# A decoder's first queries made in halves of positions, beside the convolution

**Profile.** How to read it: one execution, slowest core, us unless ns; L and a number is a source line. 1 busy time by engine, 2 the same in 40 slices (tenths; PEclk the granted TensorE clock), 3 DMA queues, 4 the chain that set the end, 5 groups by cost and what they waited for, 6 DMA issues and landing times. The chain is left out here.

```text
span 332.4 us, 9044 instructions; the slowest of 8 cores (328.0 to 332.4 us)
## 1 busy us (share of the span) xinstructions
PE 285.9 (86%) x3003; PEld 137.4 (41%) x3003; DVE 219.5 (66%) x449; ACT 213.8 (64%) x363; POOL 85.2 (26%) x157
## 2 busy tenths in 40 slices
PE   7748887879969999999989899988998887989874
PEld 2315766544633343333334333323535343554343
DVE  0266665359988889887867997799323889237332
ACT  1253954366448878878886787877886365643744
POOL 5005817415660103010002252235000114004100
PEclk9996999799999999999999999999999997999999
DMA  6999232222032222000000000000000000000001
GB/s 148 296 279 306 99 103 93 107 100 102 0 102 79 108 103 106 8 3 0 2 2 2 5 0 2 2 2 1 3 2 2 0 3 1 2 0 4 2 1 32
DMA packets 6812, 18.39 MB, mean 55 GB/s; under 512 B 928, under 2 KB 3056, under 8 KB 6768
## 3 DMA queue, kind: packets, MB, share of 16 engines
q1 hardware_dynamic: 6272, 17.65, 16.1%
q10 hardware_dynamic: 496, 0.16, 0.2%
HBM read 15.91 MB, written 1.90 MB: 54 GB/s over the span
## 5 line engine op out<-in xcount | busy, mean ns | idle before, releaser
L1244 DVE TENSOR_REDUCE mpart<-slot 128x2 f32<-128x802 f32 x128 | 122.1, 989 | 18.5 <-PE slot L1011 16.6
L1193 ACT ACTIVATE pT<-slot 128x1024 f32<-128x1024 f32 (+1 forms) x78 | 78.1, 1023 | 14.4 <-PE slot L1023 13.6
L1011 PE MATMUL slot<-Kst,Qu 64*128 64x401 f16 x256 | 43.5, 336 | 8.2 <-ACT pT L1193 4.5
L1040 PE MATMUL acc<-pT,v 128*9 128x256 f32 (+1 forms) x624 | 47.9, 381 | 0.0
L1023 PE MATMUL slot<-Qs,Kst 64*128 64x256 bf16 (+1 forms) x416 | 40.9, 273 | 2.7 <-DVE mpart L1244 1.4
L1011 PEld LDWEIGHTS slot<-Kst,Qu 64*128 64x128 bf16 x256 | 13.9, 93 | 39.6 <-issue 37.6
L1193 ACT ACTIVATE kU<-slot 128x1024 f32<-128x1024 f32 (+1 forms) x26 | 26.6, 1024 | 3.4 <-PE slot L1023 2.9
L1023 PEld LDWEIGHTS slot<-Qs,Kst 64*128 64x128 f16 (+1 forms) x416 | 14.6, 95 | 29.3 <-issue 26.5
L1919 DVE TENSOR_REDUCE c_nmax<-lring 128x2 f32<-128x256 f32 (+1 forms) x32 | 15.8, 546 | 5.1 <-PE lring L1594 5.0
L1799 ACT ACTIVATE Kst<-lring 128x256 f32<-128x256 f32 (+1 forms) x32 | 13.8, 490 | 5.5 <-PE lring L1594 5.5
L168 POOL TENSOR_TENSOR kn<-kU,krs 128x512 f32<-128x512 f32 (+1 forms) x8 | 8.3, 1032 | 34.3 <-DVE tscale L500 22.0
(11 more groups left out here) (377 smaller groups left out, 493.8 us busy)
## 6 DMA issues: line engine op xcount, KB each, us to landing
Kst<-kscr SPq DMA_DIRECT2D x32, 200.1 KB
xnat<-in_x_rows_dram SPq DMA_DIRECT2D x4, 512.0 KB, 12.7
xcols<-in_x_cols_dram SPq DMA_DIRECT2D x4, 512.0 KB, 18.2
ctxT<-in_ctx_cols_dram SPq DMA_DIRECT2D x2, 800.5 KB, 10.6
kscr<-khl SPq DMA_DIRECT2D x4, 400.2 KB
wt<-in_weights_dram SPq DMA_DIRECT2D x1, 576.0 KB, 18.0
cm<-in_const_mats_dram SPq DMA_DIRECT2D x1, 512.0 KB, 17.8
wp<-in_wp_dram SPq DMA_DIRECT2D x2, 256.0 KB, 6.4
```

The source lines that it names most:

```text
L1011: ins = mm(slot("PAIR", n)[:, o, 0:UCOL], Qu[b][64 * o:64 * o + 64, 2 * q + i, P * half:P * half + P], keys.Kst[b][64 * o:64 * o + 64, 2 * ...
L1040: ins = mm(acc[32 * i:32 * i + HD + 1, 0:L], keys.v9[b][0:r, kt, 4 * q + i, :], pT[s % PBUF][0:r, i % 2, L * (i // 2):L * (i // 2) + L], s ...
L1193: activation(pT[s % PBUF][0:r, :, :], slot("SCORES", s)[0:r, :, :], ACT.Exp).then_inc(exp_done, 1)
L1244: v.tensor_reduce(mpart[gr % 2][:, half, 2 * i:2 * i + 2, c], slot("PAIR", n)[:, :, 0:UCOL], AX.X, ALU.max)\
```

**Old kernel.**

- median of 3 runs: 331.81 us
- the profiled execution: 334.7 us, span of its slowest core 332.4 us
- TensorE (PE) busy: 285.9 us, 86%
- VectorE (DVE) busy: 219.5 us, 66%
- ScalarE (ACT) busy: 213.8 us, 64%
- GpSimd (POOL) busy: 85.2 us, 26%
- L1244, maxima of pairs: 128 of 989 ns, 122.1 us
- L1193, exponentials: 104 of 1.02 us
- first maximum: 74.5 us after the start

**Computes.**

```python
x = x + _L0_attn_ref(_layernorm(x), ...)            # gated causal Toeplitz convolution
x = x + _L0_xattn_ref(_layernorm(x), ctx_1024, ...) # cross attention
...                                                 # fp4 feed-forward, recurrence, 2nd cross attention, feed-forward

def _L0_attn_ref(x, ...):
    u = silu(xn @ Wu.T + bu); v = silu(xn @ Wv.T + bv)     # xn: x by its RMS
    o = u * toeplitz_causal(v)
    return o @ Wo.T + bo + x

def _L0_xattn_ref(x_query, x_context, ...):                # 16 heads of 8, 1601 context positions
    q = layernorm(x_query @ Wq); k = layernorm(context @ Wk); v = context @ Wv
    return softmax(q * sqrt(8) @ k.T) @ v @ Wp + bp
```

**Patch.** Positions are split in halves of 128. The gate, the output product and the addition to x are done for the first half of both rows in the middle of the first stage, and for the second half at its end. The queries of row 0's first 128 tokens are made in the first stage, up to the splitting. In the first group the pairs go by half of the queries first (8 pairs of half 0, then 8 of half 1), and half 1's query chain stands among them. `FILL` is rearranged; the down quantiser moves from ahead of the stage to steps 20 to 24 on VectorE and to step 25 on GpSimd.

```diff
 # stage_first, TensorE
-                    if m == 11:
+                    if m == 12:
                         gates()
                     if m >= LAGV and (m - LAGV) % 2 == 0:
                         convolve((m - LAGV) // 2)
+                    if m == 14:
+                        out_of(0, 2)
+                first_queries()
                 convolve(NV - 2)
+                first_variance()
                 pe.wait_ge(v_biased, NB - 1)
                 keys.values(pe, 0, pk[:, 0, :])
-                pe.wait_ge(gated, 2)
                 convolve(NV - 1)
-                out_of(0, 2)
+                pe.wait_ge(q_from_psum, 3)
+                out_of(1, 4)
+                pe.wait_ge(q_steps, 2)
+                nc.tensor.matmul(pv[:, 1, 0, 0:P], qa, g.bmat[:, :], start=True, stop=True).then_inc(q_products, 1)
                 pe.wait_ge(v_biased, NB)
                 keys.values(pe, 1, pk[:, 1, :])
-                out_of(1, 4)
+                def first_queries():
+                    pe.wait_ge(x_added, 1)
+                    nc.tensor.matmul(pu[:, 1, 0:P], cm[:, C_CENTER, :], g.xT[:, 0:P], start=True, stop=True).then_inc(q_products, 1)
+                    nc.tensor.matmul(pu[:, 0, 0:P], g.wqc[:, :], g.xT[:, 0:P], start=True, stop=True).then_inc(q_products, 1)
 # stage_first, ScalarE
-                    if n == 4:
+                    if n == 3:
                         act.wait_ge(xn_tr, 1)
...
-                    if n == 5:
+                    if n == 4:
                         act.wait_ge(u_mm, 1)
...
+                    if n == NV - 2:
+                        act.wait_ge(q_products, 1)
+                        nc.scalar.activation(xsq, pu[:, 1, 0:P], ACT.Square, scale=LN_EPS ** 0.5).then_inc(q_from_psum, 1)
...
                 act.preload_act_table_set(LN_EXP)
+                act.wait_ge(q_products, 3)
+                nc.scalar.activation(root, pv[:, 0, 0, 0:P], ACT.Ln, bias=g.eps[:, 4:5]).then_inc(q_from_psum, 1)
 # stage_first, VectorE
+                    if m == 10:
+                        gate(0, NV // 2)
+                    if m == 13:
+                        add_to_x(0)
...
-                gate(0, NV - 1)
                 gate(1, NV)
-                add_to_x(0)
+                dve.wait_ge(q_from_psum, 5)
+                v.tensor_tensor(qa, qa, root, ALU.mult).then_inc(q_steps, 1)
...
                 add_to_x(1)
+                v.tensor_copy(part(0), whole).then_inc(q_steps, 1)
+                v.tensor_tensor(left, whole, part(0), ALU.subtract).then_inc(q_steps, 1)
+                v.tensor_copy(part(1), left).then_inc(q_steps, 1)
+                v.tensor_tensor(part(2), left, part(1), ALU.subtract).then_inc(q_steps, 1)
+                v.tensor_copy(tile[:, :, 32:64], tile[:, :, 0:32]).then_inc(q_steps, 1)
 # stage_cross
-DOWN_AT = KT + 1
+DOWN_STEPS = {20: (0,), 21: (1, 2), 22: (3,), 23: (4,), 24: (5,)}
+DOWN_AT = 25
 def pair_parts(n):
     group, u = divmod(n, PAIRS)
-    return group, u // 8, u // 4 % 2, u % 4
+    return (group, u // 4 % 2, u // 8, u % 4) if group == 0 else (group, u // 8, u // 4 % 2, u % 4)
 FILL = [
-    (-1, ("CENTRE", 0)), (-1, ("QMM", 0)), (-1, ("QVAR", 0)), (-1, ("VAL", 2)), (-1, ("KEY", 4)), (-1, ("QNAT", 0)),
-    (-1, ("VAR", 4)), (-1, ("STACK", 0)), (-1, ("KEY", 5)), (0, ("VAL", 3)), (0, ("STACK", 1)), (1, ("KEY", 6)),
-    (2, ("VAR", 5)), (4, ("VAR", 6)), (5, ("VAL", 4)), (6, ("KEY", 7)), (8, ("VAL", 5)), (9, ("VAL", 6)), (10, ("STACK", 2)),
-    (11, ("VAR", 7)), (12, ("VAL", 7)), (12, ("STACK", 3)), (13, ("FOLD", 0)), (15, ("FOLD", 1)), (18, ("CENTRE", 1)), (30, ("QMM", 1)), (33, ("QVAR", 1)),
-    (35, ("QNAT", 1))]
+    (-1, ("STACKH", 0)), (-1, ("CENTRE", 0)), (-1, ("QMM", 0)), (-1, ("VAL", 2)), (0, ("QVAR", 0)), (0, ("KEY", 4)),
+    (1, ("QNAT", 0)), (1, ("VAR", 4)), (2, ("KEY", 5)), (3, ("STACKH", 1)), (3, ("VAL", 3)), (4, ("VAR", 5)), (5, ("STACK", 1)),
+    (5, ("KEY", 6)), (6, ("VAR", 6)), (7, ("VAL", 4)), (7, ("FOLD", 0)), (8, ("KEY", 7)), (8, ("FOLD", 1)), (9, ("VAL", 5)), (10, ("STACK", 2)),
+    (10, ("VAL", 6)), (11, ("VAR", 7)), (12, ("VAL", 7)), (12, ("STACK", 3)), (18, ("CENTRE", 1)),
+    (30, ("QMM", 1)), (33, ("QVAR", 1)), (35, ("QNAT", 1))]
-                for k in range(QSTEPS):
-                    late.weights.quantise_down(dve, late.quantizer, k)
-                dve.wait_ge(queries.zeroed, 1)
+                v.memset(acc[:, 0:L], 0.0).then_inc(acc_zeroed, 1)
                 for step in range(first, last):
...
+                    for k in DOWN_STEPS.get(step, ()):
+                        late.weights.quantise_down(dve, late.quantizer, k)
```

More of the change, by code:

```diff
@@ L206, in take_values, with stage_first @@
                     src[0:r, 0:P * m].rearrange("p (t h e) -> p t h e", h=HEADS, e=HD)).then_inc(self.v9_in, 1)
-def stage_first(nc, g, a, keys, queries, weights, quantizer):
+def stage_first(nc, g, a, keys, queries, weights, quantizer, late):
     with ExitStack() as ctx:
@@ L240, in stage_first @@
         cols_in, nat_in = ([sem(f"{t}_in{n}") for n in range(NG)] for t in ("cols", "nat"))
[L241 to L243 removed]
+        prod, prod_in, bmat_a, toep_in, zeroed = (sem(n) for n in ("prod", "prod_in", "bmat_a", "toep_in", "zeroed"))
+        stats, small, roots, normed, xn_tr, xn_in = (
+            sem(n) for n in ("stats", "small", "roots", "normed", "xn_tr", "xn_in"))
         v_mm, v_biased, v_in, conv_mm, u_mm, u_in, gated, out_mm, x_added = (
@@ L247, in stage_first @@
         SMALL = 16 * 5
-        EDGE = 8 * (VT - 4)
-        tokens = lambda t, part: t.rearrange("p (n t) -> p n t", n=B)[:, :, slice(0, EDGE) if part == 0 else slice(EDGE, L)]
+        HT = VT // 2
+        tokens = lambda t, part: t.rearrange("p (n t) -> p n t", n=B)[:, :, P * part:P * part + P]
+        xsq, qsq, root, qa = (t[:, 0:P] for t in (*late.sq, *late.nrs))
+        q_products, q_from_psum, q_steps = (sem(n) for n in ("q_products", "q_from_psum", "q_steps"))
         with nc.Block() as block:
@@ L384, in out_of, with first_variance @@
                     ins.then_inc(out_mm, 1)
+                def first_queries():
+                    pe.wait_ge(x_added, 1)
+                    nc.tensor.matmul(pu[:, 1, 0:P], cm[:, C_CENTER, :], g.xT[:, 0:P], start=True, stop=True).then_inc(q_products, 1)
+                    nc.tensor.matmul(pu[:, 0, 0:P], g.wqc[:, :], g.xT[:, 0:P], start=True, stop=True).then_inc(q_products, 1)
+                def first_variance():
+                    pe.wait_ge(v_biased, NB - 3)
+                    pe.wait_ge(q_from_psum, 1)
+                    nc.tensor.matmul(pv[:, 0, 0, 0:P], cm[:, C_MEAN, :], xsq, start=True, stop=False)
+                    pe.wait_ge(q_from_psum, 2)
+                    nc.tensor.matmul(pv[:, 0, 0, 0:P], cm[:, C_BMEAN, :], qsq, start=False, stop=True).then_inc(q_products, 1)
                 for m in range(NB):
@@ L443, in _ @@
                             k = VT + o
[L444 removed]
+                            act.wait_ge(small, 10)
                             if n == 0:
@@ L501, in _, with gate, add_to_x @@
                 dve.wait_ge(small, 7)
+                def gate(part, convolved):
+                    dve.wait_ge(conv_mm, convolved)
+                    dve.wait_ge(u_in, 2)
+                    for u in range(2):
+                        gates = us[:, u, :].rearrange("p (n k b) -> p k n b", n=B, b=8)[:, HT * part:HT * part + HT]
+                        conv = pc[:, part, L * u:L * u + L].rearrange("p (k n b) -> p k n b", n=B, b=8)
+                        v.tensor_tensor(gates, conv, gates, ALU.mult).then_inc(gated, 1)
+                def add_to_x(part):
+                    dve.wait_ge(out_mm, part + 1)
+                    dve.wait_ge(xn_in, 2)
+                    v.tensor_tensor(tokens(g.xT[:, :], part), tokens(pu[:, part, :], part), tokens(g.xT[:, :], part), ALU.add)\
+                        .then_inc(x_added, 1)
                 for m in range(NB):
@@ L526, in _ @@
                         weights.quantise_up(dve, quantizer, step)
[L528 to L541, removed]
-                gate(0, NV - 1)
-                gate(1, NV)
-                add_to_x(0)
-                add_to_x(1)
-                dve.wait_ge(x_added, 2)
+                gate(1, NV)
+                dve.wait_ge(q_from_psum, 3)
@@ new lines, in _ @@
+                dve.wait_ge(q_from_psum, 5)
+                v.tensor_tensor(qa, qa, root, ALU.mult).then_inc(q_steps, 1)
+                dve.wait_ge(q_steps, 1)
+                v.tensor_scalar(qa, qa, g.bias[:, 7:8], g.bias[:, 8:9], ALU.mult, ALU.add).then_inc(q_steps, 1)
+                add_to_x(1)
+                tile = queries.natural[:, 0, :, :]
+                part = lambda k: tile[:, :, 8 * k:8 * k + 7]
+                whole = pv[:, 1, 0, 0:P].rearrange("p (h d) -> p h d", d=HD)[:, :, 0:7]
@@ new lines, in _ @@
+                left = late.ytok[:, 0, :].rearrange("p (h d) -> p h d", d=HD)[:, :, 0:7]
+                dve.wait_ge(queries.zeroed, 1)
```

(68 more changed lines are left out.)

36 lines of the change are left out of this document (22 added, 14 removed).

**After the run.** Change in run time: +3.8%.

The changed kernel takes 346.02 us in the median, 331.77 before: a ratio of 1.0384 (95% interval 1.0328 to 1.0439), slower. The profiled execution took 344.4 us, that of the kernel before 334.7 us.

A forecast was written before the change was run, and what follows sets the result against it. The prediction took VectorE's maxima to set the first group's pace, one every microsecond. Its terms, 7 - 2 - 0.5 - 2 = 2.5 us less, took 331.8 to 329.3 us, range 326.0 to 332.0 us.

The forecast's parts named there:

- GpSimd's quantiser ahead of the splitting of the second group's maxima: Step 25 on GpSimd: its 4.5 us quantiser share delays TensorE's transposes at 111.06 us by about 2 us.
- The first maximum 7 us earlier: Start of the first group: less work before the first pair brings the first maximum from 74.5 to near 67.5 us.
- Given back in the first group, 2 us by VectorE's query steps: First group: second half's query steps stand between maxima, about 2 us of VectorE, so its maximum comes only 5 us earlier.
- The quantiser's steps on VectorE, 0.5 us: Steps 20 to 24: the quantiser's 2.4 us return where VectorE has 3.1 us idle in 16, TensorE 0.5; charged 0.5 us.
- the seam: Stretch from the last addition to x (64.4 us) to the first maximum (74.5 us), where VectorE does no maxima.
- what was removed: Before the first pair: down quantiser (about 2.4 us), wait for row 0's whole query chain, and key products ahead of it.
- The way to the slower side: First-group collision, first scores only 2 us earlier, GpSimd delay of 2.5 us or more never caught up: 332.5 us.
- the collision in the first group: First group: extra steps collide with the maxima and key work, so the first scores start only 2 us earlier.
- the GpSimd delay: Second group's splitting behind GpSimd's quantiser: about 2 us charged; in the slower case 2.5 us or more, never caught up.

**Why the prediction was wrong.**

I forecast 2.5 us less, 329.3 us in a range of 326.0 to 332.0, faster with a chance of 0.62. It took 346.02 us; by the ratio of 1.0384 that is about 12.7 us more than before. The main cause is the order of work on GpSimd, which made TensorE wait and its clock fall behind the wait: 5.7 us of the 9.4 by which the mean core grew. Point by point, with means of eight cores from one traced execution of each kernel unless said otherwise:

- **GpSimd's quantiser ahead of the splitting of the second group's maxima into bfloat16 parts: I charged 2 us, it costs 5.7, and it is the main cause.** The wait was forecast, at 2 us; what follows it was not. The quantiser's four kinds of step run from 109.24 to 113.75 us on the slowest core, the maximum that is ready at 110.35 us is split only behind them, and TensorE stands 2.88 us at the transposes. With the two swapped on GpSimd and nothing else touched, the ratio to the kernel before went from 1.0384 to 1.0157, and the way from the second to the third group's maximum from 25.2 back to 19.5 us. With the quantiser's move alone put into the kernel before, the ratio was 1.0178, with the same wait of 2.89 us. The Trainium skill, "TensorE: Matmul & The Clock Gate", in the section on how the array is built, calls ScalarE and VectorE strictly first in, first out, and GpSimd so for each of its cores; this trace agrees, with the split begun at 113.71 us behind a quantiser that had started at 109.24.
- **What I left out of that term was the clock.** After the wait TensorE's granted clock stands at 0.50 (1.2 GHz) in the stretches from 116 to 124 us and is back at 1.00 from 126. With 24 filler products, whose results nothing needs, in the wait it stayed at 1.00 and the way between the two maxima was 22.4 us: 2.9 us are the wait, 2.8 us the clock (1.3 to 4.2 us by core). The same page, in Part 1, says that activity is what releases the throttle, between 1.2 and 2.4 GHz; by that rule an engine that stands still also pays afterwards, and both levels are in the trace here.
- **The first maximum 7 us earlier: it came 2.6 us earlier.** I forecast it near 67.5 us, and it came at 68.1 us in the mean of the cores. But I subtracted from the 74.5 us of the profiled slowest core, and that core was late: the mean of the eight before was 70.8 us, their range 68.4 to 74.5. The start of the gain was misread, hardly its end, and that the end came out so near is in part luck: the forecast had no 2.4 us wait of TensorE at the first transposes in it, nor the half clock behind that.
- **Given back in the first group, 2 us by VectorE's query steps: it was 7.0 us, by TensorE.** I took VectorE's maxima for the pace of the first group. TensorE was busy 16.1 us of its 16.8 there, 96%, against VectorE's 15.1; after, it was busy 21.7 us of 23.8, and VectorE 16.9. Key products that stood ahead of the first pair moved in behind it. With the GpSimd order mended, putting them back ahead of it made the first pair 6.7 us later and left the first group's maximum at 89.8 us instead of 89.7. From the last addition to x (x whole) to that maximum TensorE had 3.5 us of idle time before the change (26.6 us with 23.1 busy). With the same products between these two marks, no more than that can be won by reordering them. More could be won only by taking products out: 2.3 us of the busy time are filler products alone, with nothing else running beside them, and what leaving those out would do to the clock was not tried.
- **The quantiser's steps on VectorE, 0.5 us: about right.** In the kernel before with the quantiser moved, the way between the first two maxima grew by 0.3 us in the mean, and by about 0.8 on the cores whose clock stayed at 1.00. And taking it away at the seam gave nothing: x whole to first pair stayed 9.9 us, since the queries waited for other things. I had counted it among what was removed.
- **The way to the slower side was named,** the collision in the first group and the GpSimd delay together, but priced at 332.5 us, and slower by over 0.5% had a chance of 0.14. Both parts came, the collision on TensorE rather than at the maxima; the clock, and TensorE being full in the first group, were missing from it.

The sum as measured: 1.2 more to the last bias of v, 4.0 less at the seam, 7.0 more in the first group, 1.6 less in the second, 5.7 more in the third, 0.9 more up to the eighth, 0.2 more in the last stage: 9.4 us on the mean core. The 1.6 us were not forecast. In the kernel before TensorE's clock had fallen there on six of the eight cores, and after it on none; the two cores on which it had stayed at 1.00 took 18.2 us before and 18.0 after. The time is that of the slowest core and differs by more, since the cores lie further apart after: 328.0 to 332.4 us before, 333.9 to 342.9 after, in the traced executions.

What stays open: with the order on GpSimd mended the kernel is still 1.6% slower than before, 5.2 us by that ratio, of which the mean core's traced span shows 2.4 (332.5 against 330.1). The traced executions show 2.5 us of it at the first group's maximum (89.7 against 87.2 in the kernel before and in that with the quantiser moved alone), of which the shorter second group gives back 1.6, and 0.9 us from the third to the eighth maximum; the 0.9 us appear in every kernel with the queries in halves and not with the quantiser moved alone (99.4 us). What makes them wasn't tried. For the first group there is a candidate that no run separates. In every kernel with the queries in halves TensorE waits 1.5 to 2.5 us at the first transposes behind x whole, and spends time at half clock between x whole and the first group's maximum: 3.5 us in the mean of the changed kernel's cores, 4.3 with the order mended, 3.7 with the key products put back as well. In the kernel before, and in that with the quantiser moved alone, there is none. Behind the GpSimd wait about 7 us at half clock cost 2.8 us; at that rate 4.3 us would cost 1.7, an estimate. Nor was it tried to separate the 1.2 us of the first stage from its spread from run to run.

**What to carry to other kernels.**

Before work is moved on an engine that looks idle, find the one short operation on it that another engine waits for, and put the long work behind that, never ahead: two lines of GpSimd's list in the wrong order made up over half of the loss here. Price a wait of TensorE with the slower clock behind it; the bill was twice the wait. And when a stage is to start earlier, look for which engine is full in it and count that engine's idle time on both sides of the seam, on all cores and not on the slowest alone: that idle time, 3.5 us here, is all that a mere reordering between those marks can gain. Look at what the busy time is made of as well: 2.3 us of it here were filler.

**What the runs showed of the hardware.**

- On the slowest core a stand of 2.9 us at the transposes was followed by about 10 us at half the clock (0.64 from 114 to 116 us, 0.50 to 124, 0.80 to 126); over the eight cores the mean granted clock between the second and the third maximum was 0.86 in 25.2 us, which is about 7 us at half clock (2 x 0.14 x 25.2). I had not expected a single gap in a stage that is over 90% busy to bring it down. In the half-clock stretch a pair's two products took 0.52 us and a set of eight value products 1.04 us, at full clock 0.34 and 0.62.
- No wait of that length was needed elsewhere. In the kernel before, core 1's TensorE was busy 0.79 and 0.90 us in two stretches of 2 us, with no wait over 1.2 us, and its clock stood at 0.50 from 94 to 100 us. Core 3, busy 0.78 and 1.10 us in such stretches (94 to 98 us), kept 1.00 throughout. The same list of work lost the clock in the second group on six cores of one execution and not on the other two, and lost 0.9 to 2.4 us where it did.
- TensorE didn't need useful work to keep the clock: 24 products of the identity held it at 1.00.
- The cores of one execution reach the first pair at times up to 6 us apart before (68.0 to 74.0 us) and 7 us after (63.2 to 70.2), with the same program. Part of it goes with the clock: after, the earliest core shows no time at half clock from 20 us to x whole, the latest 6.8 us; before, the latest shows 10.2 us.
